# First attention: one output bank for four heads, split probabilities for two of them, and the low parts on GpSimd

## What was changed

Five things change at once. The low parts of queries and keys move from VectorE to GpSimd. The products with the values go into one bank of 128 rows by 256 columns: each head has a stationary tile of 128 columns, zero but for its 16 (or 2 x 16) value columns, so that four heads accumulate side by side, and one copy takes the result out. Heads 0 and 1 (units 0 and 1) use fp32r matmuls, with probabilities split into a high part (ScalarE's copy) and a low part (VectorE's subtraction from the bank) and values split likewise; heads 2 and 3 keep fp32. ScalarE now copies units 0, 1 and 3, and VectorE subtracts for units 0 and 1 and copies unit 2. The turn back becomes a matmul with a selection matrix, which adds the two value parts, and the turn of queries and keys runs in fp32r.

```diff
@@ GpSimd
+                    for t in range(2):
+                        pool.wait_ge(s_dh, 4 * n + 2 * t + 2)
+                        pool.tensor_tensor(qd[:, t, :, 2:4, :], twice(q_cols(n, t)), qd[:, t, :, 0:2, :].bitcast(F32),
+                                           ALU.subtract).then_inc(s_dl, 1)
+                        pool.tensor_tensor(kd[:, t, :, 1::2, :], twice(kv_cols(n, 0, t)),
+                                           kd[:, t, :, 0::2, :].bitcast(F32), ALU.subtract).then_inc(s_dl, 1)
                 def values(n):
-                    wait_from_one(pool, s_o, 2 * n)
+                    wait_from_one(pool, s_o, n)
...
+                    for t in range(2):
+                        pool.tensor_copy(v_cols(v_part, t, 0, 0), v4[t][:, 0:2, :]).then_inc(s_v, 1)
+                    for t in range(2):
+                        pool.tensor_copy(v_cols(v_full, t, 0, 2), v4[t][:, 2:4, :]).then_inc(s_v, 1)
+                    for t in range(2):
+                        pool.wait_ge(s_v, 6 * n + t + 1)
+                        pool.tensor_tensor(v_cols(v_part, t, HD0, 0), v4[t][:, 0:2, :],
+                                           v_cols(v_part, t, 0, 0).bitcast(F32), ALU.subtract).then_inc(s_v, 1)
                 parts(0)
-                pool.memset(vp[:], 0.0).then_inc(s_zero, 1)
                 pool.memset(kT[:].bitcast(F32), 0.0).then_inc(s_zero, 1)
-                pool.wait_ge(s_zero, 2)
+                pool.memset(v_part[:].bitcast(F32), 0.0).then_inc(s_zero, 1)
+                pool.memset(v_full[:], 0.0).then_inc(s_zero, 1)
+                pool.wait_ge(s_zero, 3)
@@ ScalarE
                 def probs_turned(n):
-                    for u in (0, 2):
+                    for u in (0, 1, 3):
                         act.wait_ge(s_pT, 4 * n + u + 1)
-                        act.activation(pT_view(u), pT_bank(u), ACT.Copy).then_inc(s_pTa, 1)
+                        act.activation(pT_view(pT_hi if u < 2 else pT, u), pT_bank(u), ACT.Copy).then_inc(s_pTa, 1)
@@ VectorE
-                def parts(n):
...
                 def outputs(n):
-                    for h in range(HG0):
-                        if h % 2 == 0:
-                            dve.wait_ge(s_o, 2 * n + h // 2 + 1)
-                        r = slice(32 * h, 32 * h + 32)
-                        dve.tensor_copy(oT[r, :], bank[2 + h // 2][r, (h % 2) * S:(h % 2 + 1) * S]).then_inc(s_oc, 1)
+                    dve.wait_ge(s_o, n + 1)
+                    dve.tensor_copy(oT[:], bank[2][:, 0:S]).then_inc(s_oc, 1)
                 def probs_turned(n):
-                    for u in (1, 3):
-                        dve.wait_ge(s_pT, 4 * n + u + 1)
-                        dve.tensor_copy(pT_view(u), pT_bank(u)).then_inc(s_pTv, 1)
+                    for u in (0, 1):
+                        dve.wait_ge(s_pTa, 3 * n + u + 1)
+                        dve.tensor_tensor(pT_view(pT_lo, u), pT_bank(u), pT_view(pT_hi, u).bitcast(F32),
+                                          ALU.subtract).then_inc(s_pTv, 1)
+                    dve.wait_ge(s_pT, 4 * n + 3)
+                    dve.tensor_copy(pT_view(pT, 2), pT_bank(2)).then_inc(s_pTv, 1)
...
                 def step(cur, nxt, edge, renew):
                     maxima(nxt.n, nxt.outer)
-                    parts(nxt.n + 1)
                     outputs(cur.n)
@@ TensorE
                 def scores(g):
...
-                        wait_from_one(pe, s_pTa if u % 2 == 0 else s_pTv,
-                                      max(2 * g.n + u // 2 - 1, 0))
+                        if g.n:
+                            pe.wait_ge(s_pTa if u == 3 else s_pTv, 3 * g.n - 3 + min(u + 1, 3))
...
                 def attend(n):
-                    pe.wait_ge(s_v, 2 * n + 2)
+                    pe.wait_ge(s_v, 6 * n + 6)
+                    for h in range(HG0):
+                        if h < 2:
+                            pe.wait_ge(s_pTv, 3 * n + 2)
+                        else:
+                            pe.wait_ge(s_pTv, 3 * n + 3)
+                            pe.wait_ge(s_pTa, 3 * n + 3)
+                        for k in range(2):
+                            if h < 2:
+                                for part in (pT_hi, pT_lo):
+                                    pe.matmul(bank[2][:, 0:S], v_stationary(v_part, k, h), part[:, k, h, :],
+                                              start=h == 0 and k == 0 and part is pT_hi, stop=False, skip_group_check=True)
+                            else:
+                                last = pe.matmul(bank[2][:, 0:S], v_stationary(v_full, k, h), pT[:, k, h - 2, :],
+                                                 start=False, stop=h == HG0 - 1 and k == 1, skip_group_check=True)
+                    last.then_inc(s_o, 1)
...
                 def turn_back(n):
-                    pe.wait_ge(s_oc, 4 * n + 4)
+                    pe.wait_ge(s_oc, n + 1)
+                    pe.wait_ge(s_done, 2 * n + 1)
                     for t in range(2):
-                        last = pe.transpose(bank[2][:, t * P:(t + 1) * P], oT[:, tokens(t)], env.ident[:])
+                        last = pe.matmul(bank[3][:, t * GW:(t + 1) * GW], oT[:, tokens(t)], sel[:], start=True, stop=True)
                     last.then_inc(s_oT, 1)
```

More of the change, by code:

```diff
@@ L411, in quantised_attention @@
             kT = sl("kT", [P, 2, 2, S], F32R)
-            vp = sl("vp", [P, 2, HG0, 32])
+            VW = P + 32
+            v_part, v_full = sl("v_part", [P, 2, HG0 * VW], F32R), sl("v_full", [P, 2, HG0 * VW])
+            sel, ident_r = sl("sel", [P, GW]), sl("ident_r", [P, P], F32R)
             prob = sl("prob", [P, 4, 2, S])
             nmax, rsum, rinv = sl("nmax", [P, 4, 2]), sl("rsum", [P, 4, 2]), sl("rinv", [P, 4, 2])
-            pT = sl("pT", [P, 2, HG0, S])
+            pT_hi, pT_lo = sl("pT_hi", [P, 2, 2, S], F32R), sl("pT_lo", [P, 2, 2, S], F32R)
+            pT = sl("pT", [P, 2, 2, S])
             oT = sl("oT", [P, S])
-            s_zero = sem("zeros_ready")
+            s_zero, s_ident = sem("zeros_ready"), sem("identities_ready")
             s_dh, s_dl, s_v = sem("parts_hi_ready"), sem("parts_lo_ready"), sem("values_ready")
@@ L432, in kv_cols, with pT_view, v_cols, v_stationary @@
                 return kv_grp[:].rearrange("p g a t d -> p (g a t d)")[:, bass.ds(n * (4 * GW) + (2 * a + t) * GW, GW)]
-            def pT_view(u):
-                return pT[:, :, 2 * (u // 2):2 * (u // 2) + 2, (u % 2) * P:(u % 2 + 1) * P]
+            def pT_view(tile, u):
+                return tile[:, :, :, (u % 2) * P:(u % 2 + 1) * P]
+            def v_cols(tile, t, lo, h):
+                return tile[:, t, :].rearrange("p (h c) -> p h c", c=VW)[:, h:h + 2, lo:lo + HD0]
+            def v_stationary(tile, t, h):
+                return tile[:, t, h * P:(h + 1) * P]
             def pT_bank(u):
@@ L447, in parts @@
                         pool.tensor_copy(kd[:, t, :, 0::2, :], twice(kv_cols(n, 0, t))).then_inc(s_dh, 1)
+                    for t in range(2):
[4 more added lines that the diff above has]
+                                           kd[:, t, :, 0::2, :].bitcast(F32), ALU.subtract).then_inc(s_dl, 1)
                 def values(n):
-                    wait_from_one(pool, s_o, 2 * n)
+                    wait_from_one(pool, s_o, n)
+                    v4 = [kv_cols(n, 1, t).rearrange("p (h d) -> p h d", h=HG0) for t in range(2)]
                     for t in range(2):
-                        pool.tensor_copy(vp[:, t, :, 0:HD0], kv_cols(n, 1, t).rearrange("p (h d) -> p h d", h=HG0)
-                                         ).then_inc(s_v, 1)
+                        pool.tensor_copy(v_cols(v_part, t, 0, 0), v4[t][:, 0:2, :]).then_inc(s_v, 1)
[5 more added lines that the diff above has]
+                                           v_cols(v_part, t, 0, 0).bitcast(F32), ALU.subtract).then_inc(s_v, 1)
                 parts(0)
-                pool.memset(vp[:], 0.0).then_inc(s_zero, 1)
                 pool.memset(kT[:].bitcast(F32), 0.0).then_inc(s_zero, 1)
-                pool.wait_ge(s_zero, 2)
+                pool.memset(v_part[:].bitcast(F32), 0.0).then_inc(s_zero, 1)
+                pool.memset(v_full[:], 0.0).then_inc(s_zero, 1)
+                pool.wait_ge(s_zero, 3)
                 values(0)
@@ L491, in group @@
                     probs_turned(n)
-                act.wait_ge(s_zero, 2)
+                act.activation(ident_r[:], env.ident[:], ACT.Copy).then_inc(s_ident, 1)
+                act.wait_ge(s_zero, 1)
                 turned(0)
@@ L542, in store @@
                     for t in range(2):
-                        o4 = bank[2][:, t * P:(t + 1) * P].rearrange("p (a j d) -> p a j d", a=2, j=2)
+                        o4 = bank[3][:, t * GW:(t + 1) * GW].rearrange("p (a j d) -> p a j d", a=2, j=2)
                         inv = rinv[:, t::2, :].unsqueeze(3).broadcast_to([P, 2, 2, HD0])
```

(27 more changed lines are left out.)

## The program it belongs to

```python
scores = jnp.einsum('bhnd,bhld->bhnl', q, k) * inv_sqrt_d + mask[:, None]
attn = jax.nn.softmax(scores, axis=-1)
o = jnp.einsum('bhnl,bhld->bhnd', attn, v)
o = o.transpose(0, 2, 1, 3).reshape(B, N, C)
```

## Baseline

| what | value |
|---|---|
| time, median of 3 runs (lowest to highest) | 1438.11 us (1437.9 to 1438.25) |
| the profiled execution: its time, its span | 1438.13 us, 1436.3 us |
| busy in the steady loop, 66 to 181 us (115 us): TensorE | 113.46 us |
| VectorE | 111.22 us |
| ScalarE | 90.64 us |
| GpSimd | 20.30 us |
| granted clock in that stretch | 1.00 |

### One profiled run, no edit

One profiled execution on the slowest core, in us unless ns is written; L12 is line 12 of the kernel. 1 busy time (PEld: TensorE's weight loads), 2 busy tenths in 40 slices (PEclk: granted clock), 3 DMA queues, 4 the chain that ended last, 5 costly groups with the idle time before them and its releaser, 6 DMA issues. The chain is left out here.

```text
span 1436.3 us, 22229 instructions
## 1 busy us (share of the span) xinstructions
PE 1275.0 (89%) x7868; PEld 1098.6 (76%) x7870; DVE 1005.4 (70%) x2712; ACT 766.7 (53%) x1977; POOL 473.5 (33%) x604
## 2 busy tenths in 40 slices
PE   3699946899969898986999899899899699999998
PEld 2566625788848787875998899898898578888887
DVE  7599977354567878877887788878888454544444
ACT  1477723433347676755667666676567433333332
POOL 2211123422125443425344534445434112222221
PEclk8899976999979999998999999999999799999999
DMA  7000001122120100000000001000000133223321
GB/s 283 1 1 1 1 27 33 47 83 74 37 79 1 37 1 1 2 1 30 1 7 32 30 2 38 30 2 2 1 1 1 52 106 121 104 103 112 120 103 55
DMA packets 18942, 63.39 MB, mean 44 GB/s; under 512 B 2760, under 2 KB 4488, under 8 KB 17168
## 3 DMA queue, kind: packets, MB, share of 16 engines
q1 hardware_dynamic: 18832, 61.98, 12.4%
HBM read 60.76 MB, written 1.21 MB: 43 GB/s over the span
## 5 line engine op out<-in xcount | busy, mean ns | idle before, releaser
L1028 POOL TENSOR_TENSOR f_w_lo<-f_stage,f_w_hi 128x768 fp32r<-128x768 f32 x49 | 90.9, 1856 | 320.7 <-ACT f_w_hi L1054 320.7
L1501 POOL TENSOR_TENSOR ga_prob<-ga_prob,ga_rinv 128x128 f32<-128x128 f32 (+1 forms) x256 | 120.2, 507 | 184.9 <-DVE ga_rinv L1648 184.9
L1188 DVE TENSOR_TENSOR f_silu_weighted<-bank,f_wb 128x512 f32<-128x512 f32 x96 | 66.4, 691 | 137.4 <-ACT bank L1084 131.7
L84 PE MATMUL bank<-f_h_hi,f_w_hi 128*128 128x512 f32 x392 | 155.6, 397 | 0.0
L86 PE MATMUL bank<-f_h_hi,f_w_lo 128*128 128x512 f32 x392 | 155.5, 397 | 0.0
L85 PE MATMUL bank<-f_h_lo,f_w_hi 128*128 128x512 f32 x392 | 154.6, 394 | 0.0
L1092 ACT ACTIVATE f_act_hi<-bank 128x512 fp32r<-128x512 f32 x98 | 58.6, 598 | 162.9 <-DVE bank L1192 162.9
L1194 DVE TENSOR_TENSOR f_act_lo<-bank,f_act_hi 128x512 fp32r<-128x512 f32 x98 | 67.7, 691 | 75.2 <-ACT f_act_hi L1092 75.2
L84 PE MATMUL bank<-f_w_hi,f_act_hi 128*128 128x256 f32 x392 | 111.5, 284 | 2.9 <-DVE f_act_lo L1194 2.9
L1566 ACT ACTIVATE ga_prob<-ga_prob,ga_nmax 128x128 f32<-128x128 f32 (+1 forms) x256 | 112.6, 446 | 0.0
L86 PE MATMUL bank<-f_w_hi,f_act_lo 128*128 128x256 f32 x392 | 111.7, 285 | 0.0
(11 more groups left out here) (344 smaller groups left out, 4113.6 us busy)
## 6 DMA issues: line engine op xcount, KB each, us to landing
f_wb<-f_w_rows SPq DMA_DIRECT2D x40, 512.0 KB, 4.1
f_stage<-in_f_weights SPq DMA_DIRECT2D x49, 384.0 KB, 3.1
ga_stage_w<-in_ga_w SPq DMA_DIRECT2D x4, 1280.0 KB, 5.7
ga_stage_wo<-in_ga_wo SPq DMA_DIRECT2D x4, 1024.0 KB, 5.6
la_wo<-in_la_wo SPq DMA_DIRECT2D x1, 2048.0 KB, 15.7
x<-in_x SPq DMA_DIRECT2D x1, 1024.0 KB, 5.1
la_ctxT<-in_ctxT SPq DMA_DIRECT2D x1, 1024.0 KB, 6.9
qa_mask<-in_mask SPq DMA_DIRECT2D x1, 1024.0 KB, 10.6
```

Of the source, the lines that this page charges most:

```text
L84: pe.matmul(out, ah, bh, start=start, stop=False, skip_group_check=True)
L1028: pool.tensor_tensor(w_lo[j][:], stage[j][:], w_hi[j][:].bitcast(F32), ALU.subtract).then_inc(s_lo, 1)
L1188: dve.tensor_tensor(sgw[:], GATE[c][:], wb[r % NWB][:, c * CH:(c + 1) * CH], ALU.mult).then_inc(s_sgw, 1)
L1501: pool.tensor_tensor(prob[:, h, cols], prob[:, h, cols], rinv[:, h, t:t + 1].broadcast_to([P, cols.stop - cols.start]), ALU.mult).then_inc ...
```

## Timing with the edit

The kernel needs nearly the same time, 0.36% more.

The kernel became slower: 1443.99 us (median of 6 runs, 1443.13 to 1445.75) against 1438.18 us before (6 runs), a ratio of 1.0036 with a 95% interval of 1.0025 to 1.0047. The profiled execution took 1443.13 us, its span is 1441.3 us (before: 1438.13 and 1436.3).

A forecast was written before the change was run, and what follows sets the result against it. The prediction took a chain through ScalarE's copy and VectorE's operations to bound the loop: from 1438.18 us, +8.1 us over 15 steps, about +2 before the loop and -2.5 after it gave 1445.5 us, range 1440.5 to 1451.

The forecast's parts named there:

- main mechanism: Attention loop: VectorE's subtractions wait for ScalarE's copy of unit 0, making a new chain that lengthens the step by 0.54 us.
- The chain's length: Attention loop, first maximum to the next: 5.92 + 0.07 + 1.80 + 0.57 = 8.36 us, +8.1 us over 15 steps.
- 1.80 us for three operations: VectorE in each loop step: two subtractions and a copy in order, each as long as a copy, take 1.80 us.
- 0.57 for store and inverse: End of each loop step: store and inverse up to the next maximum take 0.57 us.
- the hand-over: Loop step, ScalarE's first probability copy to VectorE's first subtraction: copy 0.59 us, semaphore about 0.07 us (an estimate).
- a step of about 6.7 us by busy time: Attention loop: by busy time alone, with VectorE and TensorE freed, the step would fall to about 6.7 us.
- the freed time of VectorE and TensorE would lie idle: Loop step: time freed on both engines lies idle ahead of the subtractions; VectorE loses about 0.8 and 1.3 us of work.
- The stretch from the first maximum to ScalarE's copy: Loop step: 5.92 us to the end of ScalarE's first probability copy, neither end moved by the change.
- The fill: Ahead of the attention loop: grows by about 2 us, from GpSimd's subtractions and larger memsets in series.
- The tail: After the attention loop's last step: shrinks by about 2.5 us, from a shorter attend and one copy.

## Review

### Why the prediction was right, and where its terms were off

The prediction was 1445.5 us (range 1440.5 to 1451, slower with a chance of 0.82); 1443.99 was measured, slower by 0.36%. Direction, range and main mechanism were right; three smaller terms were not. They partly cancelled, and that the sum came within 1.5 us is to that extent luck.

**The main cause.** The change makes VectorE subtract a high part that ScalarE has to copy first, and ScalarE reaches that copy only at the end of its list. The step of the loop is then a chain: first maximum to ScalarE's first copy of probabilities 5.33 us (the same before and after), 0.61 us to VectorE's first subtraction, 1.80 us for two subtractions and a copy in a row, 0.57 us to the next first maximum, 8.31 us at full clock against 7.82 before. VectorE's busy time fell from 7.56 to 6.18 us a step, and the difference is waiting: of its 32.4 us idle between 66 and 181 us, 16.3 are spent waiting for ScalarE's high part and 12.9 for TensorE's products, the latter mostly in steps at the lower clock. Two runs isolate it. With VectorE's copy moved ahead of the two subtractions, into that wait, and nothing else altered but TensorE's waits to match, the step was 7.72 us and the kernel 1436.11 us (0.9971 of the kernel before). With the split, and so both subtractions, left out and the other parts of the change kept, the step was 7.25 us and the kernel 1429.21 us (0.9931). So the split of probabilities in this place, with what it does to the clock, costs about 15 us against its own absence (1.0036 against 0.9931), more than the other parts of the change gain together (about 10 us).

**The chain's length.** It was forecast from the rows of before as 8.36 us, 0.54 longer than before, +8.1 us over 15 steps. At full clock it measured 8.31, +7.4 us. The two terms that carried it, 1.80 us for three operations and 0.57 for store and inverse, came out to the hundredth. The 0.05 us lie in the hand-over: 0.59 us for ScalarE's copy and 0.07 for a semaphore (an estimate) were forecast, and 0.61 us lay between the start of the copy and that of the subtraction. The figure that the chain was held against, a step of about 6.7 us by busy time, was given without a sum; the fullest engine of a step at full clock was TensorE with 7.19 us.

**That the freed time of VectorE and TensorE would lie idle.** Right. With the low parts of queries and keys put back on VectorE its wait shrank from 1.76 to 0.98 us, the step at full clock stayed at 8.31 us and the kernel took 1442.17 us. GpSimd's longer list (3.69 us of a step) was not the limit either: with the copy moved it was as long, in a step of 7.72 us.

**What the sum had no term for: TensorE's clock.** TensorE's freed time became a pause of 0.98 us ahead of the scores, and in every second step the products with the values, which follow the scores behind such a pause, ran at the lower of the two clocks (1.2 GHz; the mean granted clock of such a step was 0.81). The turn of keys then came late, ScalarE waited 0.44 us for it, and the step took 8.87 us. The stretch from the first maximum to ScalarE's copy, whose ends the prediction took for fixed, thus grew from 5.33 to 5.87 us in these steps. Over the loop that is 128.78 - 15 x 8.31 = 4.1 us, 3.9 of them in the seven long steps, where 128.78 us lie between the first and the last reciprocal. With six turns of the identity that nobody reads put into the pause the clock stayed at 1.00 from the second step on, the steps took 8.31 us, and the kernel took 1440.97 us (1.0008, with an interval of 0.9996 to 1.0019). The Trainium skill, "TensorE: Matmul & The Clock Gate", section "A second HAM failure mode: psum-queue depth-cycling", says that short idle times of TensorE between groups of matmuls can make its clock swing between the two levels; this trace agrees, with 1.00 and 0.81 in turn. The kernel with the low parts put back, whose clock stayed up as well and whose loop is as long (124.92 us, 124.96 with the turns), stood at 1.0027 (1.0013 to 1.0040). So the longer chain alone is plain in the loop, but whether without the clock it makes the whole kernel slower beyond the noise these two runs leave open.

**The fill.** Forecast to grow by 2 us, it shrank by 1.36 (first reciprocal at 63.88 instead of 65.24 us). I counted GpSimd's longer list but overlooked that VectorE's first subtractions had waited for GpSimd's zeroing, which now comes behind them, and that the turn of queries and keys, now in fp32r, is shorter: it starts 0.35 us earlier (52.27 instead of 52.62 us), the scores follow 1.94 instead of 2.65 us after it, and the first maximum started at 55.04 instead of 56.10 us. The tail was sized well: from the last reciprocal to the next stage it fell from 6.02 to 4.21 us (-1.81, forecast -2.5).

**After the attention.** Loop (128.8 us between the first and the last reciprocal, 117.3 before), fill and tail give 11.5 - 1.4 - 1.8 = +8.3 us, and the next stage does begin 8.3 us later (196.87 instead of 188.56). The span grew by 5.0 only, so 3.3 us came back behind the change, in stages that it does not touch: the delay is 5.5 us at the end of the next stage's routing (a copy at 251.2 instead of 245.7 us; the normalisation ahead of it took 4.56 us instead of 8.07), 6.9 us at the last stage's (1154.2 instead of 1147.3), and 5.0 at the end (granted clock in that stage's first 33 us: 1.00 instead of 0.95). How much of this is steady stays open: with the copy moved, the normalisation was as short, and yet the time from the attention's end to the end of the span was 1433.5 - 185.7 = 1247.8 us, as before the change (1436.3 - 188.6 = 1247.7). In one profiled execution each, that stretch took from 1244.4 us (the changed kernel) to 1250.9 us (without the split); what sets it stays open, and a difference of a few us of the whole kernel cannot be put down to the loop alone. So the sum of 1445.5 came within 1.5 us of the measurement with a fill term 3.4 us too high, no term for the clock (4.1 us) and none for this (-3.3).

### What to carry to other kernels

Busy time taken off the fullest engine counts only if the order of the lists lets the next work come earlier: here VectorE's work fell by 1.4 us a step (111.22 of 115 us before is 7.56 of 7.82) and all of it ended as waiting, because the new work hung on the last group of entries of another engine's list. Write the step as a chain from one instruction to the same one a step later and add up the rows; then look at which operations on it need not be there, since one copy moved into the wait was worth more than the whole loss. And when TensorE stops being full, ask what its pauses do to its clock.

### What the runs showed of the hardware that was not expected

In the changed kernel a pause of TensorE of 0.98 us ahead of the scores was followed by products at the lower clock, in every second step. A pause of 0.75 us in the same place, in each step of the kernel with the copy moved, left the clock at 1.00, as did 0.69 us ahead of the turn (with the low parts put back on VectorE) and 0.26 us ahead of the scores (with six turns put into the pause). In these three kernels TensorE also stood idle less in a step as a whole: 0.79, 0.88 and 0.44 us against 1.12 in the changed kernel's steps at full clock. And a single pause of the same length, 0.98 us ahead of the last product before the change, was followed by a clock of 1.00 (the row of the timeline, then that of the stretch):

```profile
182.54 3.67 PE L616 MATMUL bank<-qa_pT,qa_vp 128*128 128x512 f32 x8 [0.98 <-DVE qa_o_tok L546]
...
182.54:186.21 3.67, 3.67 (x8) 1.40 (x8) 1.03 (x3) 0.00 (x0) 0.00 (x0) 1.00 0.00 0
```

So whether the one pause counts, its recurrence or the idle time of the step as a whole these runs do not show.

The next stage's normalisation has two lengths. VectorE's normalising instructions and GpSimd's subtraction for the weights run at the same time there; the timeline of before, and then that of after (start us, us, engine, line, operation):

```profile
212.84 8.07 DVE L158 TENSOR_SCALAR f_xn<-x,f_moments,f_rstd 128x256 f32<-128x256 f32 x8 [1.76 <-POOL f_rstd L166]
...
214.62 3.80 POOL L1028 TENSOR_TENSOR f_w_lo<-f_stage,f_w_hi 128x768 fp32r<-128x768 f32 x2 [1.12 <-ACT f_w_hi L1054]
```

```profile
221.22 4.56 DVE L158 TENSOR_SCALAR f_xn<-x,f_moments,f_rstd 128x256 f32<-128x256 f32 x8 [1.77 <-POOL f_rstd L166]
...
223.63 3.83 POOL L1049 TENSOR_TENSOR f_w_lo<-f_stage,f_w_hi 128x768 fp32r<-128x768 f32 x2 [1.74 <-ACT f_w_hi L1075]
```

GpSimd began 1.78 us after VectorE before and 2.41 us after it now, and more of the eight instructions had got through by then: the shortest take 0.40 us, the longest 2.42 before and 1.90 after. The kernels with the copy moved and with the low parts put back had the short length (4.57, 4.56), with GpSimd 2.50 and 2.55 us behind; those with six turns put into the pause and without the split had the long one (8.07, 8.06), with GpSimd 1.76 and 1.73 us behind. The Trainium skill, "SBUF — State Buffer", section "Who interferes with whom", says that some VectorE instructions and GpSimd's exclude each other from a shared pair of ports for a whole instruction; the 0.40 us that become 2.42 beside a GpSimd subtraction fit that, but no run here took the two apart. So a stage that the change does not touch became 3.5 us shorter, and in all six profiled executions its length went with how far the two engines lay apart there.
